# Operands of GpSimd's additions and differences placed 2 elements apart modulo 4

## The diff under test

The four m tiles get the row pitch of u, 266 elements, in place of 260, and each use of one starts 0 to 3 elements into the row, chosen so that the m element and the u element that are added lie 2 apart modulo 4 in every row. The two y tiles get a row pitch of 258 in place of 257, so that y one row down lies 2 apart modulo 4 from y (before: 1).

```diff
-        m = [sb(f"m{s}", [P, CR, W + 4])[:, :, 0:W] for s in range(MP)]
+        m_tiles = [sb(f"m{s}", [P, CR, UC]) for s in range(MP)]
...
+        def m_tile(j):
+
+            di, base, outer = pool_pairs[j]
+            first = (di * UC + base + 2) % 4
+            return m_tiles[j % MP][:, :, first:first + W]
...
-                    nc.gpsimd.tensor_scalar(m[j % MP], dx[s][:, top:top + CR, lo:lo + W], high, low,
+                    nc.gpsimd.tensor_scalar(m_tile(j), dx[s][:, top:top + CR, lo:lo + W], high, low,
...
-                        nc.gpsimd.tensor_tensor(m[j % MP], rows, m[j % MP],
+                        nc.gpsimd.tensor_tensor(m_tile(j), rows, m_tile(j),
...
-                        nc.gpsimd.tensor_tensor(m[j % MP], m[j % MP], rows, ALU.add).then_inc(m_ready, 1)
+                        nc.gpsimd.tensor_tensor(m_tile(j), m_tile(j), rows, ALU.add).then_inc(m_ready, 1)
...
-                                        pair_relu(s, k, pool_pairs[relu_pairs[j]], m[relu_pairs[j] % MP]) \
+                                        pair_relu(s, k, pool_pairs[relu_pairs[j]], m_tile(relu_pairs[j])) \
...
-                        src = m[j % MP]
+                        src = m_tile(j)
...
-        y = [sb(f"y{s}", [P, VR + 1, W + 1]) for s in range(2)]
+        y = [sb(f"y{s}", [P, VR + 1, W + 2])[:, :, 0:W + 1] for s in range(2)]
```

## The program it belongs to

```python
# x: (8, 32, 256, 256) float32
x = x + L0(_gn(x), finsler_params)      # dilation
x = x + L1(_gn(x), proj, dw, bn, off)   # conv, offsets, resampling
return x

def dilation(u, kernel, r):             # r = 5, ks = 11, 121 taps
    pad = jnp.pad(u, ((0, 0), (0, 0), (r, r), (r, r)), constant_values=NEG)
    kflat = kernel.reshape(C, ks * ks)
    def body(acc, idx):
        di, dj = idx // ks, idx % ks
        sl = jax.lax.dynamic_slice(pad, (0, 0, di, dj), (Bn, C, H, W))
        return jnp.maximum(acc, sl - kflat[:, idx][None, :, None, None]), None
...
def _L1_conv_ref(x, ...):
    out = 1x1 projection of x
    h = gelu(batchnorm(3x3 depthwise conv of out))
    offset = tanh(1x1 conv of h to 2 channels) * half a pixel, about the pixel's middle
    return _grid_sample_bilinear(x, grid)   # four corners, weighted
```

## Where the time went without the edit

| | |
|---|---|
| median of the runs | 10327.33 us |
| profiled execution: time, span | 10330.04 us, 10328.2 us |
| VectorE (DVE) busy | 9972.2 us, 97% |
| GpSimd (POOL) busy | 9430.7 us, 91% |
| ScalarE (ACT) busy | 9184.8 us, 89% |
| TensorE (PE) busy | 8605.7 us, 83% |
| mean granted clock of TensorE | 0.965 |
| from 2000 to 4000 us, in the dilation | DVE 1945.63, POOL 1903.48, ACT 1871.25, PE 1689.67 us busy |
| from 9500 to 10328 us, mostly resampling | DVE 778.60, POOL 778.97, ACT 579.79, PE 719.73 us busy |

### Its profile

How to read it: one execution, slowest core, us unless ns; L and a number is a source line. 1 busy time by engine, 2 the same in 40 slices (tenths; PEclk the granted TensorE clock), 3 DMA queues, 4 the chain that set the end, 5 groups by cost and what they waited for, 6 DMA issues and landing times. The chain is left out here.

```text
span 10328.2 us, 72612 instructions
## 1 busy us (share of the span) xinstructions
PE 8605.7 (83%) x18068; PEld 3331.9 (32%) x18068; DVE 9972.2 (97%) x5624; ACT 9184.8 (89%) x6857; POOL 9430.7 (91%) x3274
## 2 busy tenths in 40 slices
PE   2888888888888888888888888888888887997998
PEld 0333333333333333333333333333333332443333
DVE  8999999999999999999999999999999998999999
ACT  2999999999999999999999999999999997888776
POOL 2999999999999999999999999999999996777999
PEclk9999999999999999999999999999999998999999
DMA  8888878888888888788888888888888876444776
GB/s 320 152 155 154 153 153 156 159 158 157 157 157 158 157 158 160 150 158 160 157 157 157 156 156 156 159 157 159 157 158 157 157 139 132 173 189 178 264 278 253
DMA packets 442070, 1751.41 MB, mean 170 GB/s; under 512 B 23889, under 2 KB 130385, under 8 KB 392785
## 3 DMA queue, kind: packets, MB, share of 16 engines
q0 software_dynamic: 278528, 1110.51, 60.5%
q1 hardware_dynamic: 163152, 636.41, 16.3%
HBM read 391.58 MB, written 201.33 MB: 57 GB/s over the span
## 5 line engine op out<-in xcount | busy, mean ns | idle before, releaser
L559 PE MATMUL chain<-dx,mats 128*128 128x512 f32 x10240 | 5007.4, 635 | 922.9 <-ACT chain L609 921.4
L500 POOL TENSOR_TENSOR m<-m,u 128x2048 f32<-128x2048 f32 x1024 | 4817.0, 4891 | 25.0 <-ACT m L591 23.9
L688 DVE SCALAR_TENSOR_TENSOR acc_a<-m,kt,acc_a 128x2048 f32<-128x2048 f32 x1344 | 3162.9, 2353 | 74.0 <-POOL m L500 22.7
L559 PEld LDWEIGHTS chain<-dx,mats 128*128 128x128 f32 x10240 | 1923.6, 197 | 4006.5 <-ACT chain L609 2089.1
L609 ACT ACTIVATE chain<-chain,gap_r 128x1024 f32<-128x1024 f32 x2560 | 2699.5, 1089 | 233.7 <-PE chain L559 231.6
L688 DVE SCALAR_TENSOR_TENSOR acc_a<-t,kt,acc_a 128x2048 f32<-128x2048 f32 x1024 | 2412.0, 2355 | 34.2
L471 POOL DMA_DIRECT2D t<-u x1024 | 1680.5, 1752 | 396.8 <-ACT t L591 335.5
L496 POOL TENSOR_TENSOR m<-u,m 128x2048 f32<-128x2048 f32 x384 | 1914.8, 4986 | 0.0
L591 ACT ACTIVATE t<-dx,gap_l 128x2048 f32<-128x2048 f32 x768 | 1541.6, 2007 | 0.7 <-DVE acc_a L688 0.7
L559 PE MATMUL chain<-u,mats 128*128 128x512 f32 x3072 | 1456.0, 605 | 74.0 <-ACT chain L609 74.0
L688 DVE SCALAR_TENSOR_TENSOR acc_a<-u,kt,acc_a 128x2048 f32<-128x2048 f32 x576 | 1357.1, 2356 | 20.5
(11 more groups left out here) (144 smaller groups left out, 7133.1 us busy)
## 6 DMA issues: line engine op xcount, KB each, us to landing
t<-u POOLq DMA_DIRECT2D x1024, 1059.0 KB, 8.8
u<-x_dram SPq DMA_DIRECT2D x32, 2688.0 KB, 30.8
xw<-x_scratch SPq DMA_DIRECT2D x62, 1152.0 KB, 7.3
xt<-x_dram SPq DMA_DIRECT2D x32, 2048.0 KB, 14.4
x_scratch<-x SPq DMA_DIRECT2D x64, 1024.0 KB, 10.6
h_scratch<-h SPq DMA_DIRECT2D x32, 2048.0 KB, 7.2
hw<-h_scratch SPq DMA_DIRECT2D x64, 1024.0 KB, 9.3
out_dram<-res SPq DMA_DIRECT2D x64, 1024.0 KB, 4.9
```

Source lines behind the costliest of these rows:

```text
L500: nc.gpsimd.tensor_tensor(m[j % MP], m[j % MP], rows, ALU.add).then_inc(m_ready, 1)
L559: added = nc.tensor.matmul(chain[h][:, r:r + 2, :], weight, src[:, top:top + 2, dj:dj + W], start=False, stop=True, skip_group_check=True)
L688: nc.vector.scalar_tensor_tensor(out=acc_a[:], in0=src, scalar=k_base, in1=acc_a[:], op0=ALU.subtract, op1=ALU.max).then_inc(a_done, 1)
```

## Forecast, written ahead of the run

The prediction took VectorE, busy 97% of the span, to set the end of both stages. About 30 us from the dilation and 12 from the resampling made 42 us: 10327 - 42 = 10285 us, range 10245 to 10328.

## Measured

The edit hardly moved the run time (-0.45%).

| | before | after |
|---|---|---|
| median | 10327.33 us | 10280.85 us |
| ratio, 95% interval | | 0.9955 [0.9940, 0.9969] |
| profiled execution: time, span | 10330.04, 10328.2 us | 10278.26, 10276.5 us |
| VectorE busy | 9972.2 us | 9963.5 us |
| GpSimd busy | 9430.7 us | 8875.8 us |

The time fell by 46.5 us by the medians and by 51.7 us between the two profiled spans. GpSimd lost 555 us of busy time, VectorE and ScalarE less than 10 each: the new spacing made only GpSimd's work cheaper, and less than a tenth of what it saved came out at the end.

A forecast was written before the change was run, and what follows sets the result against it.

The forecast's parts named there:

- VectorE sets the end of the dilation: Dilation: VectorE, busy 97% of the span, sets the end; it waited 22.7 and 19.7 us for GpSimd's pair additions and differences.
- VectorE sets the end of the resampling too: Resampling: VectorE, not GpSimd, sets the end, and it waited 8.6 us for dd.
- VectorE's listed waits, 51 us: Both stages: VectorE's waits for GpSimd, 22.7, 19.7 and 8.6 us, are what a faster GpSimd can give.
- the spacing sets the cost: GpSimd additions: cost depends on operand distance modulo 4; 4558 ns at 0 apart, 4.13 us from start to start where rows alternate.
- 3.7 us for an addition at 2 apart: GpSimd: m additions and dv at 2 apart take 3.7 us, freeing 22 x 0.4, about 9 us, in every chunk.
- 30 us in the dilation: Dilation: of 42 us of waits about 30 go, as some turn into waits for TensorE's chains or ScalarE.
- 12 us in the resampling: Resampling: dv 0.9 us shorter removes the wait for dd, 8.6 us listed and perhaps as much in small gaps, so 12.
- Both stage sums: The expected gains of the dilation, about 30 us, and of the resampling, 12 us; together 42 us.
- The way to the slower side: Dilation: if 2 apart is slow, m costs 4.55 us, 64 chunks lose about 3 us each, near 10520 us; slower 0.04.

## Looking back

### Why the prediction was right

The main cause of the 46.5 us: with its operands 2 apart modulo 4 an addition of GpSimd takes 3.8 us in place of 4.13, and its difference dv (y one row down minus y) 3.82 us in place of 4.55, and so VectorE no longer waits for them. In the dilation VectorE's waits for pair additions went from 42.4 to 2.2 us, and the stage became 35.2 us shorter. In the resampling, where GpSimd's three differences had set the pace, a window went from 11.77 to 11.50 us, together 16.6 us. With the m tiles moved alone the kernel was 34.6 us faster than before (ratio 0.9964), with the y tiles alone 16.5 us (0.9984).

Point by point:

- That VectorE sets the end of the dilation: held. With half of the elements of each pair addition left out, GpSimd had 600 us less to do in 2000 us and the kernel took 10280.24 us, the time of the changed kernel (10280.85). That shows it for the kernel after; for the one before it is read from VectorE's busy time, 97% of the stage, and its waits.
- That VectorE sets the end of the resampling too: did not hold for the kernel before. There GpSimd made dh, dv and dd without a gap, 3.56 + 4.64 + 3.55 = 11.75 us for a window of 11.77, and the chain that ended last ran through GpSimd (5% of the span). The change brought GpSimd's round to about 11.0 us, and VectorE's ten operations, 11.50 us, became the limit. So the gain there is the difference between the two engines' rounds, 0.27 us a window. In every kernel of this study with a slow dv the chain that ended last ran through GpSimd, in every one with a quick dv through VectorE.
- That VectorE's listed waits, 51 us, are what a faster GpSimd can give: near the 51.7 us between the profiled spans, but by luck in part. The dilation gave 35.2 us for 42.4 listed, and the resampling 16.6 us for 8.6.
- That the spacing sets the cost, read from 4558 ns at 0 apart and from 4.13 us where quick and slow rows alternate: held. With all operands 0 apart and nothing else changed, the additions follow each other after 4.50 us and the kernel takes 10451.68 us, 1.2% more than before.
- 3.7 us for an addition at 2 apart: a little too low. It is 3.76 and 3.78 us for m and 3.82 us for dv. The forecast took twice 4.13 us, a time from start to start, less 4.56 us, a duration. Start to start an addition at 0 apart takes 4.50 us, and 2 x 4.13 - 4.50 is 3.76. So a chunk frees 22 x 0.36, about 8 us, and not 9.
- 30 us in the dilation: mis-sized by 5. Of 42.4 us of listed waits 40.2 went, and only 3 us came back as waits for TensorE's chains (69.0 to 71.9 us); the prediction had let 12 come back.
- 12 us in the resampling: mis-sized by 5. The list of waits had 8.6 us, of which 7.0 went. VectorE's idle time fell by 10.5 us in all (31.2 to 20.7), short gaps included. The other 6.1 us are in none of its gaps: its busy time fell from 742.4 to 736.3 us, mostly as operations that do not wait overlap. A wait for dd showed as 0.19 us and set the next operation back by 0.28.
- Both stage sums erred to the low side, to 42 us in all, while the medians moved by 46.5 us: 10285 us was forecast and 10280.85 measured.
- The way to the slower side, all additions slow and a time near 10520 us: its condition is met by operands 0 apart, and its price was put too high. That kernel took 10452 us, since an addition costs 4.50 us and not 4.55, and so GpSimd needs 8 us more in a chunk and not 9; less the 6 us that it was idle that leaves 2, and a chunk grew by 2.0 us (from 132.8 to 134.8) and not by 3.

One point the prediction left unexplained: it counted half the rows as slow whether they alternated between 0 and 2 apart or between 1 and 3. With m put 1 or 3 above u in every row it was seen that the first operand minus the second counts: 0 and 1 are slow (4.5 us), 2 and 3 quick (3.8 us). Each alternation of before held one of either kind, (4.5 + 3.8) / 2 = 4.15 us, near the 4.13 us seen for both.

### What to carry to other kernels

A saving on an engine off the limit is worth the waits of the limiting engine for it, and little else: 555 us less busy time on GpSimd gave 46.5 us. Settle for each stage which engine is the limit, by the time from the start of one round to the next on each engine. In the resampling GpSimd's round of 11.75 us filled the window of 11.77, though VectorE was busy nearly as long, and the saving there counted until VectorE's 11.50 us was reached. A list of waits is no bound in such a stage: it had 8.6 us and the stage gained 16.6, since short gaps and the lost overlap of operations are not in it. If two operands of a GpSimd addition can be shifted freely, a pitch and a start that put the first 2 above the second modulo 4 cost next to nothing, and 2 serves both orders of the operands.

### What the runs showed of the hardware

The cost of a GpSimd addition or difference of 2048 float32 elements by the first operand minus the second, modulo 4 elements:

| first minus second | pair addition, start to start | dv (y rows apart), duration |
|---|---|---|
| 0 | 4.49 and 4.50 us | 4.54 us |
| 1 | 4.49 and 4.51 us | 4.55 us |
| 2 | 3.76 and 3.78 us | 3.82 us |
| 3 | 3.76 and 3.80 us | 3.82 us |

The Trainium skill, in "GPSIMD Engine Reference", section 3.1, gives 4497 ns for a two-input addition of this size. By the first two rows the trace agrees. The Trainium skill explains the figure, in section 2.1 of the same "GPSIMD Engine Reference", by a single read port that the two operands take turns on, with about 2.5 cycles per element as the floor; at the 1.2 GHz of its section 1 that would be, as an estimate from the Trainium skill, 4.27 us for 2048 elements. By the last two rows the measured time is 0.45 to 0.51 us below it, so here the measurement decides.

One case stands outside the table: dh and dd, whose operands are exactly neighbouring elements of one row, lie 1 apart and take 3.60 us, in every kernel of this study. What in GpSimd makes 0 and 1 slow, and why true neighbours are spared, stays open.

The start of an m tile that is 0 to 3 elements into a row cost the other engines next to nothing: VectorE's fold took 2353 ns before and after, ScalarE's write of m 2004 ns and now 2011.
